# Projection stage: the row tiles of a group are normalised by two engines

**Profile.** How to read it: one execution, slowest core, us unless ns; L and a number is a source line. 1 busy time by engine, 2 the same in 40 slices (tenths; PEclk the granted TensorE clock), 3 DMA queues, 4 the chain that set the end, 5 groups by cost and what they waited for, 6 DMA issues and landing times. The chain is left out here.

```text
span 3845.8 us, 100478 instructions
## 1 busy us (share of the span) xinstructions
PE 3517.7 (91%) x33384; PEld 2544.3 (66%) x33384; DVE 3356.8 (87%) x5333; ACT 2678.5 (70%) x5398; POOL 2671.3 (69%) x2449
## 2 busy tenths in 40 slices
PE   7868768899999999999999999999999999888695
PEld 6423134478777878787777877787777777664231
DVE  7789453399999999999999999999999999887891
ACT  5665477577777777777777777777677777557554
POOL 0012100199999999999999999999999999800121
PEclk9989879899999999999999999999999999989898
DMA  8549798522122122112212211211221111195487
GB/s 310 198 144 314 263 352 305 148 70 59 43 63 66 37 56 65 51 36 67 65 37 54 74 44 31 81 54 40 60 65 43 37 40 42 41 313 200 144 309 260
DMA packets 397751, 450.13 MB, mean 117 GB/s; under 512 B 83341, under 2 KB 215053, under 8 KB 396941
## 3 DMA queue, kind: packets, MB, share of 16 engines
q1 hardware_dynamic: 292254, 338.48, 29.2%
q10 hardware_dynamic: 105008, 105.40, 8.2%
HBM read 291.24 MB, written 152.57 MB: 115 GB/s over the span
## 5 line engine op out<-in xcount | busy, mean ns | idle before, releaser
L1691 POOL TENSOR_TENSOR scan_ch<-scan_hs,scan_c_bc 128x512 f32<-128x512 f32 x2048 | 2532.0, 1282 | 185.3 <-DMA scan_c_bc<-projected 115.1
L1652 DVE TENSOR_TENSOR_SCAN scan_hs<-scan_decay,scan_h_last,scan_bx 128x512 f32<-128x512 f32 x2048 | 2439.2, 1259 | 26.3 <-PE scan_bx L1734 23.1
L1515 ACT ACTIVATE scan_decay<-scan_neg_dt,scan_a_pos 128x512 f32<-128x512 f32 x2048 | 1407.7, 712 | 0.3 <-DVE scan_hs L1652 0.2
L1734 PE MATMUL scan_bx<-scan_b_diag,scan_u_time 64*128 64x128 f32 x16384 | 1196.8, 286 | 20.4 <-DVE scan_hs L1652 14.9
L1760 PE MATMUL scan_acc<-spare_spare,scan_ch 128*128 128x128 f32 x8192 | 1192.5, 282 | 16.3 <-POOL scan_ch L1691 10.9
L1734 PEld LDWEIGHTS scan_bx<-scan_b_diag,scan_u_time 64*128 64x128 f32 x16384 | 1001.1, 188 | 285.1 <-DVE scan_hs L1652 162.5
L1760 PEld LDWEIGHTS scan_acc<-spare_spare,scan_ch 128*128 128x128 f32 x8192 | 885.0, 141 | 259.7 <-POOL scan_ch L1691 95.5
L573 POOL TENSOR_TENSOR ffn_pre_blk<-ffn_const,ffn_ms_pre 128x128 f32<-128x128 f32 x64 | 27.9, 439 | 400.4 <-PE ffn_xp L706 263.3
L1485 ACT ACTIVATE scan_ln1p<-scan_work 128x512 f32<-128x512 f32 x128 | 76.8, 600 | 312.6 <-PE scan_work L1711 312.6
L722 PE MATMUL ffn_yp<-ffn_wb,ffn_y_slots 128*128 128x512 f32 x512 | 249.9, 634 | 8.0 <-ACT ffn_y_slots L894 8.0
L580 POOL TENSOR_TENSOR ffn_mix_blk<-ffn_const,ffn_ms 128x32 f32<-128x32 f32 x256 | 56.6, 252 | 219.4 <-PE ffn_op L757 127.1
(11 more groups left out here) (235 smaller groups left out, 3661.6 us busy)
## 6 DMA issues: line engine op xcount, KB each, us to landing
carried_rows<-x_dram SPq DMA_DIRECT2D x32, 1024.0 KB, 6.4
ffn_ring<-x_dram SPq DMA_DIRECT2D x32, 1024.0 KB, 5.8
carried_rows<-x SPq DMA_DIRECT2D x32, 1024.0 KB, 9.4
normed<-project_xT ACTq DMA_DIRECT2D x8, 4096.0 KB, 18.5
spare_spare<-normed SPq DMA_DIRECT2D x128, 256.0 KB, 2.7
scan_x_blk<-x SPq DMA_DIRECT2D x128, 256.0 KB, 2.7
x<-scan_o_sb ACTq DMA_DIRECT2D x128, 256.0 KB, 2.2
ffn_rows<-x SPq DMA_DIRECT2D x32, 1024.0 KB, 6.6
```

Of the source, the lines that this page charges most:

```text
L1515: A.activation(decay[:, n % RSLOTS, :], neg_dt[:, j % 2, :], ACT.Exp, scale=a_pos[:, j % DT, n:n + 1]).then_inc(s["decay"], 1)
L1652: V.tensor_tensor_scan(hs[:, n % HSLOTS, :], decay[:, n % RSLOTS, :], bx[n // 2 % 2][:, n % 2::2], h_last[:, j % DT, n:n + 1], ALU.mult, A ...
L1691: POOL.tensor_tensor(ch[:, n % GSLOTS, :], hs[:, n % HSLOTS, :], c_bc[:, par, n, :], ALU.mult).then_inc(s["scaled"], 1)
L1734: mm = PE.matmul(bx[p % 2][:, first:first + P], u_time[rows, j % 2, a, :], b_diag[rows, par, p, a, :, :].rearrange("p t e -> p (t e)"), st ...
```

**Timings so far.**

| | before |
|---|---|
| median of 3 runs | 3851.61 us (3849.74 to 3858.52) |
| profiled execution | 3847.61 us, span 3845.8 us, mean granted TensorE clock 0.958 |
| busy share PE, PEld, DVE, ACT, POOL | 91%, 66%, 87%, 70%, 69% |
| projection stage | about 499 to 723 us of the span |
| DMA engines' busy share in 540 to 620 us | 0.99 to 1.06 in each 20 us |
| DMA engines' busy share in 660 to 720 us | 0.60 |

**Task.**

```python
def _layernorm(x, axis=-1, eps=1e-05):
    m = jnp.mean(x, axis=axis, keepdims=True)
    v = jnp.var(x, axis=axis, keepdims=True)
    return (x - m) / jnp.sqrt(v + eps)

x = x + 0.5 * ffn(_layernorm(x), ...)
x = x + attn(_layernorm(x), ...)          # attn begins with: xp = jnp.einsum('bld,rd->blr', x, x_proj_w)
x = x + 0.5 * ffn(_layernorm(x), ...)
```

**Change tried.** VectorE normalises tiles 2 and 3 of each group with `tensor_scalar` (multiply, add), in place; ScalarE keeps tiles 0 and 1. VectorE does this behind each signal of a row, for all groups that the row covers, before it goes on with the next statistics. TensorE waits for both counts.

```diff
         @block.vector
         def _(dve):
+            def normalise_groups(b, begin, end):
+                for g in range(begin, end):
+                    for q in range(Q // 2, Q):
+                        tile = xh[:, bass.ds((b % 2) * R + g * Q + q, 1), :]
+                        r = b * R + g * Q + q
+                        V.tensor_scalar(tile, tile, st.row[:, 1, bass.ds(r, 1)], st.row[:, 2, bass.ds(r, 1)],
+                                        ALU.mult, ALU.add).then_inc(s["norm_v"], 1)
+
+            dve.wait_ge(s["row"], 1)
+            normalise_groups(0, 0, G // 2)
             row_statistics(nc, dve, st, s, xh, 0, 1)
+            dve.wait_ge(s["row"], 2)
+            normalise_groups(0, G // 2, G)
             with dve.Fori(1, BLOCKS, 1) as b:
                 row_statistics(nc, dve, st, s, xh, b)
+                dve.wait_ge(s["row"], b + 2)
+                normalise_groups(b, 0, G)
...
-                    pe.wait_ge(s["norm"], n * Q + Q)
+                    pe.wait_ge(s["norm"], (n + 1) * Q // 2)
+                    pe.wait_ge(s["norm_v"], (n + 1) * Q // 2)
...
             def normalise_group(n, early=False):
                 wait_for_row(act, s, n, early)
-                for q in range(Q):
+                for q in range(Q // 2):
                     normalise(nc, st, xh[:, bass.ds((n % (2 * G)) * Q + q, 1), :],
                               n * Q + q).then_inc(s["norm"], 1)
```

More of the change, by code:

```diff
@@ L1331, in _ @@
             act.wait_ge(s["sent"], 16 + 16 * CHUNKS)
-PROJECT_SIGNALS = ["const", "weights", "norm", "tp_full", "xT_in", "proj_full", "proj_in", "sent",
+PROJECT_SIGNALS = ["const", "weights", "norm", "norm_v", "tp_full", "xT_in", "proj_full", "proj_in", "sent",
                    "zeroed", "bn", "stat", "ve", "pow", "row"]
```

**Forecast.** The prediction bounded the gain by 17.5 us of TensorE's waits due to ScalarE's load; about 4 us at the early stall and third block plus 5.4 us at the fourth gave 9.5 us, so 3842 us, range 3834 to 3849 us.

**Outcome.** Change in run time: -0.27%.

| | before | after |
|---|---|---|
| median | 3852.93 us of 8 runs (3849.74 to 3860.2) | 3843.95 us of 8 runs (3835.25 to 3851.15) |
| ratio after to before, 95% interval | | 0.9973, 0.9961 to 0.9984 |
| profiled execution, span | 3845.8 us | 3843.1 us |
| projection stage, first normalisation to last projection eviction | 499.41 to 722.67: 223.3 us | 498.09 to 715.55: 217.5 us |

The change makes the kernel faster by 9.0 us, or 6 to 15 us by the interval. The two profiled executions differ by less, 2.7 us: the stage is 5.8 us shorter, but the scan behind it, whose code is the same, is 7.0 us longer in the second trace (2612.1 and 2619.1 us from the start of its first step to the end of its last); the rest of the program makes up the other 3.9 us. So the stage is read from its own window, not from the span.

What follows compares the result with a forecast made beforehand.

Steps and rivals of the forecast that it cites:

- ScalarE's load: Projection stage, TensorE's waits before its transposes: 50.0 - 12.3 - 12.7 - 7.5 = 17.5 us that ScalarE's work can explain.
- a stall on the DMA engines: Projection stage: 7.48 us of wait behind a ScalarE queue entry that took 7.52 us while DMA engines were full; left out.
- One block start: Last block's start: halving ScalarE's 8.58 us piece to 4.3 us was claimed worth about 5.4 us.
- the 1.6 us for the clock: Last block's start: the group behind TensorE's idle times ran at a lower clock, 3.57 us instead of 1.97 us.
- has no slack: VectorE behind the second row: eight tiles delay the second block's row by up to 3 to 5 us, eating its gain.
- the stall near 594 us: Projection stage: moves forward by only a few microseconds, as loads and stores fill the DMA engines until about 620 us.
- The other side: Projection stage: VectorE's tiles delay both rows by 5 us each and stores hold the old pace, 3856 us.
- the sum, 3842 us: Whole kernel: 9.5 us of the 17.5 us gained, about 4 us plus 5.4 us, giving 3842 us.
- the early stall and the third block: Projection stage, the stall at 594 us and the third block: together about 4 us of gain.

**Why the prediction was right, and which step of it failed.**

The main cause: ScalarE normalised twelve tiles in one piece at the start of each block while TensorE waited, and the change halves that piece, 8.58 us to 4.34 us at the fourth block. The kernel gains 9.0 us, 3852.93 to 3843.95 us (ratio 0.9973, 0.9961 to 0.9984). With half of the transposed rows left out, so that each chunk's store is 2 MB instead of 4 MB, the same change gains 12.8 us (3839.52 to 3826.73 us), and the projection stage of one trace each goes from 212.9 to 199.5 us.

With the full traffic ScalarE is held longer in issuing its small stores of projected rows. The seven of them that it issues inside the stage took 25.3 and 22.2 us together in two traces after the change, 14.0 and 17.2 us in two before it, and 2.5 us with half stores. That these stalls take a part of the gain is likely, but the times do not show it: the interval of the full change, 6 to 15 us, holds 12.8 us as well.

- The prediction took 17.5 us of TensorE's 50.0 us of waits in front of its transposes as ScalarE's load, leaving out the start, the wait for the second statistics row and a stall on the DMA engines. That bound held: with half stores the change brought 13.3 us of the stage, and the waits of TensorE that remained there are the start (13.3 us) and the two waits for statistics rows (18.1 and 5.8 us), with nothing else over 0.4 us.
- One block start was priced at 1.7 + 2.1 + 1.6 = 5.4 us, two idle times and one group at the lower clock. In the first pair of traces this held at the fourth block: the idle times went from 1.68 and 2.07 us to 0.26 us and none, and the transposes from 3.57 to 1.91 us, which is 5.2 us. In the second pair it did not: the idle times went from 1.67 and 2.06 us to 0.27 and 1.64 us, and the transposes took 2.03 us in both, so the gain was 1.8 us. Of five traces in which ScalarE normalises all tiles of the fourth block, only the first has the slow group; in the others it takes 2.01 to 2.04 us. So the 1.6 us for the clock was sized by one execution.
- **The step that failed: behind the second row VectorE "has no slack", and so "eight tiles at 0.4 to 0.6 us push the row of the second block back by up to 3 to 5 us, which eats the gain at its start."** VectorE's tiles took what was said, 3.74 us for eight, one every 0.46 us. But VectorE had slack: before the change it stood 2.45 us for the last load of that block, and 2.67 and 2.92 us for the last two loads in a second trace. After the change it still stood 1.05 and 0.98 us for the last load, so the load and not VectorE's work set the time of the row. The row came 54.8 and 58.8 us after the stage's start in two traces before, and 57.0 us in both traces after: no delay outside the variation. With the projected stores moved to SyncE's queue it came 60.9 us after the start with the change and 57.8 us without, and there too VectorE stood for the last two loads, 1.70 and 2.67 us. The second block started 58.9 and 62.4 us after the stage's start before, 59.1 and 59.2 us after; with half stores 60.7 us without the change and 58.6 us with it. That the first pair shows no gain at that start is thus not shown to be VectorE's doing. Why the last load comes when it does stays open.
- The stores and loads were said to fill the DMA engines until about 620 us, so that the stall near 594 us would move forward by a few microseconds only. From the stage's start it ended at 94.7 and 101.1 us in two traces before, and at 94.1 and 91.6 us in two after; it was 7.5 and 9.0 us long before, 9.8 and 7.6 us after. Right in direction, but the first pair moved by about 0.5 us and the second by 9.5 us. That ScalarE, by being early, would be held by an issue of the same kind at the third block too, 5.27 us where it was 0.38 us, was not foreseen: in the first pair of traces the third block took 49.1 us with the change and 48.9 us without, in the second pair 44.5 and 49.2 us.
- The other side, both rows delayed by 5 us and the stage at its old pace with 3856 us, did not come about: the second statistics row came at 26.9 and 27.0 us after the stage's start where it had come at 26.5 and 27.2 us, and the second block's row as said above.

That the sum, 3842 us, came near 3843.95 us is in part luck. It had about 4 us for the early stall and the third block and 5.4 us for the fourth block's start. In the two pairs of traces the fourth block's first transposes came 1.9 and 14.6 us earlier, and the stage behind them was 3.9 and 1.0 us shorter. The sum also took off a part of the gain for a delay by VectorE that was not seen.

How the stalls and the stores hang together is shown to this point. In these runs ScalarE is held in issuing a small store only where a store of 4 MB stands in front of it in ScalarE's own queue. With 2 MB stores in their place each issue took 0.34 to 0.38 us, at one point with the DMA engines at a busy share of 1.04 and the 2 MB store 10 us from landing; so full engines and an unfinished store in front are not enough to hold it. With the small stores moved to SyncE's queue no issue on ScalarE took over 0.48 us. That the 4 MB store's own length in the queue is what counts is the reading that fits both; no run varies it alone, as half stores also halve the traffic. The move to SyncE did not help the stage with the change, 216.6 us, because SyncE sent the store 19.0 us after the rows were ready, behind its loads, and ScalarE then waited 12.61 us for it to land.

**What to carry to other kernels.**

Where an engine does a piece of work for several groups in one go at a block's start, look at what waits behind the whole piece: halving it pays the idle time there, 1.7 and 2.1 us at the fourth block here, and not the engine's busy share. A lower clock behind the idle time is worth counting only if more than one trace has it. Before counting such gains at every block, look at what the engine issues there: an engine that gets on faster meets its own small store behind its own large one sooner, and is held in the issue. A gain of some microseconds in such a stage needs several traces, since one trace of each kernel put the stage's gain at 5.8 us and the other pair at 15.6 us.

**What the runs showed of the hardware.**

- Issuing a 192 KB store from ScalarE took 0.35 us where the store in front of it was 2 MB, and up to 9.84 us where it was 4 MB; where it was held, it ended 4.7 us (DMA share 0.81 in these 4.7 us) to 13.6 us (share about 1) after the 4 MB store had been issued, which itself took 12.6 and 27.1 us to land. ScalarE's evictions waited behind it although the buffer that they write was free: the store of the chunk that had it, issued at 549.82 us, took 27.8 us to land, so until 577.6 us, and the eviction started at 592.23 us.
- With 2 MB stores an issue of 0.35 us fell into a stretch in which the DMA engines' busy share was 1.04 at 386 GB/s, so full DMA engines alone did not hold the issuing engine.
- The same wait of TensorE, 2.07 and 2.06 us at the same place in two executions of the kernel before, was followed once by a granted clock of 0.52 (16 transposes in 3.57 us) and once by 1.00 (2.03 us).
- Loads of 1 MB took a median of about 6.2 us to land in 520 to 540 us of the kernel before, and 10.4 us in 580 to 600 us, where the 4 MB stores run beside them. The Trainium skill, "DMA: Bandwidth & Descriptors", section "Queues, rings and completion order", says that each DMA engine takes packets from the queues that have work in turn; the trace agrees, since neither of the two queues shuts the other out.
- `tensor_scalar` with two scalars per partition, 128 x 512 in f32, took 540 ns on VectorE (median) and one followed the other every 0.46 us. ScalarE's `activation` for the same tile took about 0.81 us, one every 0.71 us in a piece of twelve. The Trainium skill, "VectorE: DVE Perf Modes", section "The perf-mode tier table (the rule you actually need)", gives 1227 ns for such an f32 operation on 2048 elements, of which a plain quarter is an estimate of 307 ns that sets nothing aside for a fixed cost of each instruction; the trace is slower, and the trace decides.
- The scan behind the stage, which none of these kernels speeds up, took 2612.1 to 2619.1 us in the ten traces (those of the half stores read half of the stored rows twice), so that one span can hide or feign a gain of this size.
